# A mixture-of-experts block on eight cores: tokens run straight into the experts, the routing table and its sums in another order, a shorter tail

### Which lines change?

- **Order of stages.** The biases and both convolutions of pair 1, with `RELU` and `TANH`, leave the stretch between `TOKENS` and `LOGITS` (and step 0) and go in front of the tokens. The warming matmuls there become `WARM.1`, `CONV1.1`, `WARM.3` (before `WARM.5`), the single one ahead of `LOGITS` goes; after the expansion of step 0 there are four (before two).
- **LOGITS** of pair 0 starts on the left half of the tokens and waits for the right half in its middle.
- **LATE.** `TOKEN_CENTRE1` one step earlier; `TOKEN_NORMALISE0/1` (`BETWEEN`) of step 2 between the two products of VectorE; `PLACES`, `SHARE`, `FIRST` in step 3 (before 4).
- **Table.** Pair 0 in parts for steps 4; 5; 6-7; 0-1; 2-3 (before 4; 5-7; 0-3), pair 1 in 8; 9-10; 11-12; 13-15 (before 8; 9-10; 11-15). The part 2-3 of pair 0 is sent behind part 11-12 of pair 1.
- **Sums.** `weigh` in steps 8, 9, 11, 12; the three sums go from GpSimd to VectorE, right behind it. `gather`, `untranspose`, `finish_first` two steps later (13, 14, 15).
- **Tail.** The right half first. Step 15's projection goes whole into separate banks (4 right, 2 left); ScalarE copies the sum of bank 5 once step 14 is projected; VectorE adds copy and projection into `last_sum`; each half is transposed once.

```diff
-DISPATCH_PARTS = ((slice(PLAIN, PLAIN + 1), slice(PLAIN + 1, EP), slice(0, PLAIN)), (slice(0, 1), slice(1, 3), slice(3, EP)))
+DISPATCH_PARTS = ((slice(PLAIN, PLAIN + 1), slice(PLAIN + 1, PLAIN + 2), slice(PLAIN + 2, EP), slice(0, 2), slice(2, PLAIN)),
+                  (slice(0, 1), slice(1, 3), slice(3, 5), slice(5, EP)))
-    T_VECTOR.1 RESIDUAL0.0 GATED1.0 KEEP_T_VECTOR.1 POOLED.1 WARM.5 TOKEN_STATS0.0 RESIDUAL1.0 KEEP_POOLED.1
-    TOKEN_AGGREGATE0.0 TOKEN_INVERSE0.0 TOKEN_STATS1.0 TOKEN_AGGREGATE1.0 TOKEN_INVERSE1.0 TOKEN_CENTRE0.0
+    T_VECTOR.1 RESIDUAL0.0 GATED1.0 KEEP_T_VECTOR.1 POOLED.1 CONV2_BIAS.1 CONV1_BIAS.1 WARM.1 TOKEN_STATS0.0 RESIDUAL1.0 KEEP_POOLED.1 CONV1.1 WARM.3
+    TOKEN_AGGREGATE0.0 TOKEN_INVERSE0.0 RELU.1 CONV2.1 TANH.1 TOKEN_STATS1.0 TOKEN_AGGREGATE1.0 TOKEN_INVERSE1.0 TOKEN_CENTRE0.0
-    CONV1_BIAS.1 CONV1.1 RELU.1 WARM.1 LOGITS.0 KEEP_LOGITS.0 TOP.0 PLACES.0 SHARE.0 FIRST.0 WEIGHTS.0
+    LOGITS.0 KEEP_LOGITS.0 TOP.0 PLACES.0 SHARE.0 FIRST.0 WEIGHTS.0
...
+BETWEEN = ("TOKEN_NORMALISE0", "TOKEN_NORMALISE1")
+WEIGH_AT = (8, 9, 11, 12)
-AT_GATHER, AT_UNTRANSPOSE, AT_FINISH = 3, 4, 5
+AT_GATHER, AT_UNTRANSPOSE, AT_FINISH = 5, 6, 7
+TABLE_ORDER = (((0, 0), (0, 1), (0, 2), (0, 3)), ((1, 0), (1, 1), (1, 2), (0, 4), (1, 3)))
...
 # VectorE, weigh(n)
                 nc.vector.tensor_tensor(t_buf[:, n, :], t_buf[:, n, :], disp[:, 0, n, :], ALU.mult).then_inc(weighed, 1)
+                if n:
+                    dve.wait_ge(weighed, n + 1)
+                    if n > 1:
+                        dve.wait_ge(accumulated, n - 1)
+                    nc.vector.tensor_tensor(acc[:, 0, :], acc[:, 0, :] if n > 1 else t_buf[:, 0, :], t_buf[:, n, :], ALU.add).then_inc(accumulated, 1)
...
+            def keep_last(h):
+                dve.wait_ge((sum_left_kept, sum_right_kept)[h], 1)
+                dve.wait_ge(y_last, 2 - h)
+                nc.vector.tensor_tensor(last_sum[:, columns[h]], ps_last[h][:, columns[h]], acc[:, 1, columns[h]], ALU.add).then_inc(last_kept, 1)
...
 # TensorE
                 if n == 0:
-                    warm(2, 1)
+                    warm(4, 1)
...
-            project(STEPS - 1)
-            project_last_right()
-            pe.wait_ge(last_left_kept, 1)
-            pe.wait_ge(o_made, 1)
-            untranspose(bank[6], range(J // 2), acc[:, 1, :]).then_inc(acc_T, 1)
-            pe.wait_ge(sum_right_kept, 1)
-            for i in range(J // 2):
-                nc.tensor.matmul(bank[RIGHT_BANKS[i]][:, 0:C], acc[:, 1, (J // 2 + i) * P:(J // 2 + i + 1) * P], eye[:], start=True, stop=False)
-            pe.wait_ge(last_right_kept, 1)
-            for i in range(J // 2):
-                last = nc.tensor.matmul(bank[RIGHT_BANKS[i]][:, 0:C], last_right[:, i * P:(i + 1) * P], eye[:], start=False, stop=True)
-            last.then_inc(acc_T, 1)
+            for h in (1, 0):
+                project_last(h)
+            for h in (1, 0):
+                pe.wait_ge(last_kept, 2 - h)
+                untranspose(bank[(0, 7)[h]], range(J // 2), last_sum[:, columns[h]]).then_inc(acc_T, 1)
```

More of the change, by code:

```diff
@@ L217, in build, with late @@
         order = stage_order()
-        late = [(name, 1) for name in LATE]
+        def late(n, between):
+            return [(name, 1) for name in LATE if LATE[name] == n and (name in BETWEEN) == between]
         parts = [slice(i * W_EXPERTS, (i + 1) * W_EXPERTS) for i in range(W_PARTS)]
@@ L360, in _ @@
             for n in range(STEPS - 2):
-                for stage, c in late:
-                    if LATE[stage] == n:
-                        stage_of(stage, c)
+                for stage, c in late(n, False):
+                    stage_of(stage, c)
                 if n + 2 >= PLAIN:
                     scale(n + 2)
-                if EP - 1 <= n < EP + PLAIN - 2:
-                    accumulate(n - EP + 2)
         @block.scalar
@@ L446, in silu @@
                         keep_dispatch(AT_DISPATCH.index(n))
+                    if e == 0:
+                        for stage, c in late(n, True):
+                            stage_of(stage, c)
             act.wait_ge(consts, 1)
@@ L645, in _ @@
                 hidden(n, 0)
+                for stage, c in late(n, True):
+                    stage_of(stage, c)
                 hidden(n, 1)
-                for stage, c in late:
-                    if LATE[stage] == n:
-                        stage_of(stage, c)
-                if EP - 2 <= n < EP - 2 + PLAIN:
-                    weigh(n - EP + 2)
+                for stage, c in late(n, False):
+                    stage_of(stage, c)
+                if n in WEIGH_AT:
+                    weigh(WEIGH_AT.index(n))
                 if n - EP == AT_GATHER:
@@ L655, in _ @@
                     finish_first()
-            keep_last_right()
-            for h in range(2):
+            for h in (1, 0):
+                keep_last(h)
+            for h in (1, 0):
                 finish_last(h)
@@ L813, in project, with project_last @@
                     pe.wait_ge(y_kept, PLAIN)
-                first_sum, last_sum = n <= PLAIN or n == EP, n < PLAIN or n in (EP - 1, STEPS - 1)
-                own = columns[0] if n == STEPS - 1 else slice(0, TOK)
+                first_sum, last_sum = n <= PLAIN or n == EP, n < PLAIN or n in (EP - 1, STEPS - 2)
                 for e, part in enumerate(halves[::-1]):
-                    last = nc.tensor.matmul(y_psum(n)[part, own], w3[:, 2 * (n % EP) + e, :], g_buf[:, n % 2, e, own], start=first_sum, stop=last_sum)
+                    last = nc.tensor.matmul(y_psum(n)[part, :], w3[:, 2 * (n % EP) + e, :], g_buf[:, n % 2, e, :], start=first_sum, stop=last_sum)
                 last.then_inc(y_made, 1)
-            def project_last_right():
-                pe.wait_ge(hidden_last, 1)
+            def project_last(h):
+                if h:
+                    pe.wait_ge(hidden_made, 2 * STEPS)
+                else:
+                    pe.wait_ge(hidden_last, 1)
                 for e, part in enumerate(halves[::-1]):
-                    last = nc.tensor.matmul(ps_last[part, columns[1]], w3[:, E - 2 + e, :], g_buf[:, (STEPS - 1) % 2, e, columns[1]], start=True, stop=True)
+                    last = nc.tensor.matmul(ps_last[h][part, columns[h]], w3[:, E - 2 + e, :], g_buf[:, (STEPS - 1) % 2, e, columns[h]], start=True, stop=True)
                 last.then_inc(y_last, 1)
```

69 lines of the change are left out of this document (29 added, 40 removed).

### Where does the old version spend its time?

One profiled execution on the slowest core, in us unless ns is written; L12 is line 12 of the kernel. 1 busy time (PEld: TensorE's weight loads), 2 busy tenths in 40 slices (PEclk: granted clock), 3 DMA queues, 4 the chain that ended last, 5 costly groups with the idle time before them and its releaser, 6 DMA issues. The chain is left out here.

```text
span 87.7 us, 1406 instructions; the slowest of 8 cores (85.1 to 87.7 us)
## 1 busy us (share of the span) xinstructions
PE 75.2 (86%) x442; PEld 35.4 (40%) x442; DVE 48.3 (55%) x184; ACT 31.6 (36%) x83; POOL 29.0 (33%) x55
## 2 busy tenths in 40 slices
PE   0049999979999999969993999999996999999980
PEld 0016478868875533152520233323322226143360
DVE  4588744359315697853676136856760563454640
ACT  6023425240111635545464333353332240533420
POOL 5256120003200300650415902399509993000000
PEclk9999999999999999999999999999999999999998
DMA  1336621810000000369990018989920000010002
GB/s 30 107 93 176 166 64 23 203 25 0 0 0 7 0 0 15 116 182 238 190 220 15 15 62 220 101 93 231 206 60 0 0 0 0 0 60 0 0 0 60
DMA packets 7999, 6.52 MB, mean 74 GB/s; under 512 B 3128, under 2 KB 5944, under 8 KB 7992
## 3 DMA queue, kind: packets, MB, share of 16 engines
q1 hardware_dynamic: 7992, 6.44, 32.9%
HBM read 6.11 MB, written 0.33 MB: 73 GB/s over the span
## 5 line engine op out<-in xcount | busy, mean ns | idle before, releaser
L791 PE MATMUL bank<-xst,w 64*128 64x512 f32 x64 | 33.4, 634 | 0.0
L607 DVE TENSOR_TENSOR g_buf<-s_buf,bank 128x512 f32<-128x512 f32 x31 | 21.3, 688 | 21.3 <-ACT s_buf L444 18.4
L444 ACT ACTIVATE s_buf<-bank 128x512 f32<-128x512 f32 x31 | 18.5, 598 | 26.6 <-PE bank L791 26.5
L797 PE MATMUL bank<-x_d,w 64*128 64x512 f32 x48 | 23.0, 617 | 0.9 <-POOL x_d L356 0.9
L356 POOL TENSOR_TENSOR x_d<-xst,disp 128x512 f32<-128x512 f32 x12 | 15.5, 1311 | 13.6 <-DMA disp<-dispatch 10.6
L817 PE MATMUL bank<-g_buf,w 128*64 128x512 f32 (+1 forms) x64 | 16.8, 604 | 0.0
L791 PEld LDWEIGHTS bank<-xst,w 64*128 64x128 f32 x64 | 11.1, 195 | 10.0 <-DVE g_buf L607 7.3
L797 PEld LDWEIGHTS bank<-x_d,w 64*128 64x128 f32 x48 | 7.6, 186 | 6.4 <-issue 4.7
L797 PE MATMUL bank<-xst,w 64*128 64x512 f32 x16 | 9.2, 692 | 0.0
L817 PEld LDWEIGHTS bank<-g_buf,w 128*64 128x64 f32 x64 | 3.2, 134 | 12.2 <-issue 10.6
L328 POOL TENSOR_TENSOR rstd<-spread,minus_half 128x2 f32<-128x2 f32 x4 | 2.8, 696 | 13.1 <-DVE spread L484 13.0
(11 more groups left out here) (119 smaller groups left out, 86.4 us busy)
## 6 DMA issues: line engine op xcount, KB each, us to landing
disp<-dispatch SPq DMA_DIRECT2D x2, 640.0 KB, 10.5
w<-in_L_ffn_w SPq DMA_DIRECT2D x8, 128.0 KB, 3.5
disp<-dispatch SPq DMA_DIRECT2D x2, 512.0 KB, 9.0
disp<-dispatch SPq DMA_DIRECT2D x2, 384.0 KB, 5.8
w<-in_L_ffn_w SPq DMA_DIRECT2D x1, 512.0 KB, 4.9
disp<-dispatch SPq DMA_DIRECT2D x4, 128.0 KB, 3.0
disp<-dispatch SPq DMA_DIRECT2D x2, 256.0 KB, 4.8
xs<-in_x SPq DMA_DIRECT2D x2, 128.0 KB, 2.1
```

The costliest lines, as they stand in the source:

```text
L444: nc.scalar.activation(s_buf[:, e, :], ps_h1[e][:, :], ACT.Silu).then_inc(silu_done, 1)
L607: nc.vector.tensor_tensor(g_buf[:, n % 2, e, :], s_buf[:, e, :], ps_h2[e][:, :], ALU.mult).then_inc(hidden_made, 1)
L791: nc.tensor.matmul(ps_h1[e][:, :], w12[gate, i, :], xst[gate, q, :], start=True, stop=True).then_inc(h1_made, 1)
L797: nc.tensor.matmul(ps_h2[e][:, :], w12[up, i, :], right, start=True, stop=True).then_inc(h2_made, 1)
```

### What were the times without the change?

| | |
|---|---|
| median of 3 runs (lowest, highest) | 90.13 us (89.82, 90.4) |
| the profiled execution's own time | 89.47 us |
| its span, first to last instruction, slowest core (core 2) | 87.7 us |
| spans of cores 0 to 7 | 85.7, 86.9, 87.7, 87.2, 85.4, 85.7, 85.1, 86.2 us |
| busy, TensorE matmul / VectorE / ScalarE / GpSimd | 75.2 / 48.3 / 31.6 / 29.0 us |
| chain that ended last: PE, DMA, SyncE's queue | 21%, 12%, 4% of the span |

### Did it help?

Run time went down by 5.1%.

The changed kernel takes **85.35 us** in the median of four runs (85.16 to 85.92), against 89.97 for the kernel before beside it (89.68 to 90.4): ratio 0.949, 95% interval 0.943 to 0.956. Forecast were 84.5 us in a range of 82.8 to 86.6. The profiled execution took 85.92 us, the slowest of its four, and 89.47 before: 3.55 less where the sum said 5.27. In some executions, of the kernel before too, cores of one die show a lower granted clock or the time lies over 1.5% above the kernel's fastest; ratios and their intervals leave these out, medians do not.

A forecast was written before the change was run, and what follows sets the result against it. It took the slowest core's TensorE as the bound: steps of 2.93 us, small stages and three holes. Terms of 5.27 us off the 87.7 us span gave 82.4, hence 84.2 to 84.9 in time; forecast 84.5, range 82.8 to 86.6.

The forecast's parts named there:

- Hole 1: TensorE's wait before pair 1's token transposes for the normalised tokens; forecast gain 0.90 us (0.6 to 0.9).
- Hole 2: TensorE's 1.49 us wait before step 5's dispatch transpose for the routing of pair 1; forecast gain 1.16 us.
- Hole 3: Step 11 lasting 4.89 us in place of 2.93, its scaled tokens late; forecast gain 1.96 us.
- Tail: End of the kernel, right half projected first so the last sums come earlier; forecast gain 0.40 us (0 to 0.8).
- Head: Stretch up to step 1: small stages moved ahead of the tokens, earlier clock rise; forecast gain 1.1 us (0.2 to 2.1).
- VectorE in steps 9, 11, 12: Weighting and sum, 1.5 us beside two products in a 2.93 us step, fit; cost 0, or 0.1 to 0.2 a step.
- `dT` 0.25 later at step 9: ScalarE keeps `dT` behind its silu, so step 9's scaling comes later; forecast cost 0.25 us (0 to 0.5).
- Part 13-15 of the table, margin 1.0: This part arrives at 69.0 us against a need at 70.0; cost 0, up to 1.0.
- B: Rival: clock high on every core from the tokens on, 1.0 us more gain, 83.4 us; chance 0.17.
- C: Rival: table becomes the bound, parts 9-10 and 13-15 later and the clock no earlier, 86.5 us; chance 0.15.
- D: Rival: dense run from step 1 to the end lowers the granted clock, so the kernel is slower; chance 0.04.
- E: Rival: no effect on the slowest core, holes filled by other waits, time within 1%; chance 0.04.

The follow-up runs named there:

- routing_late: Changed kernel with `PLACES`, `SHARE` and `FIRST` of pair 1 back in step 4: 86.87 us, 0.969 of the kernel before.
- experiment 5: Changed kernel with one part undone at a time: table 88.91 and 88.18 us, head 86.67, tail 86.21, routing of pair 1 86.87.
- head_as_before: Changed kernel with pair 1's small convolutions and the warming matmuls back in their old places, split `LOGITS` kept: 86.67 us, 0.970 of the kernel before.
- experiment 2: Changed kernel with weighting and sums still on VectorE but in steps 6, 7, 12, 13: 84.96 us, 0.943 of the kernel before.
- Experiment 4: Changed kernel with ScalarE keeping pair 1's transposed dispatch matrix (`dT`) ahead of its silu of step 5: 85.57 us, 0.949 of the kernel before.
- table_as_before: Changed kernel with both pairs' table sent in the parts and order of before: 88.91 and 88.18 us, the two of four runs that count.

### Why was the prediction right, and where it failed?

The time lies in the range, 0.85 us above the forecast. Step by step:

- **Hole 1 (0.90): right,** 1.03 in the stretch. No wait stands ahead of the token transposes.
- **Hole 2 (1.16): right in size,** 1.11 on core 5 and 1.34 on the other seven, and `routing_late` gives it back. With the wait of 0.33 for VectorE's product as what is late next, steps 4 and 5 were forecast at 7.74 - 1.16 = 6.58; they are 6.63 on core 5 and 6.40 on the other seven.
- **Hole 3 (1.96): right,** 1.97, and right that it was the table and not GpSimd's sums. Undone alone it costs more, 2.5 us or above, for the reasons seen in experiment 5.
- **Tail (0.40): right,** 0.40; the two halves' sums and transposes leave one wait of 0.17 us on TensorE.
- **Head (1.1): the term "tokens start 0.3 us later" was mis-sized.** TensorE, core 4, the first matmuls of steps 0 and 1:

```profile
26.56 1.06 PE L800 MATMUL bank<-xst,w 64*128 64x512 f32 x1
...
30.16 0.69 PE L800 MATMUL bank<-xst,w 64*128 64x512 f32 x1
```

  Step 0 was forecast at 26.0. On core 5 the tokens' transposes start at 23.94, 1.15 us later than on the same core before (22.79), and on core 2 at 23.50 against 22.68, 0.82 later. The four small groups took 0.50 (two), 0.31 and 0.41 us, 1.22 and not 0.8 to 1.0. The warming paid too little: runs of two and six records took 0.72 and 1.58 us up to the next group, one run of ten took 2.43. By these three a matmul (two records) costs 0.43, and each run 0.29 besides. So one matmul less, in two runs in place of one, paid 0.13 us and not 0.5. The rise to the high level was forecast for 27.7 on the slowest core; on core 4 the first records are 1.06 us long and those from 28.12 on 0.59, so that part was met there. Core 5, the slowest in the end, was already at the high level when its step 0 started at 27.02: a start 1.0 us later than forecast and a step 0.66 us shorter, two errors that in part cancel. Step 1 came at 30.06 to 30.16 and not at 29.7. From core 2 before to these the gain is 0.66 to 0.76 us; the 1.1 us against `head_as_before` equals the forecast, but its latest core starts step 1 at 31.27 where the kernel before had 30.82, so that agreement is partly luck.
- **VectorE in steps 9, 11, 12: this step failed.** The prediction called it "Cost 0, if the slack is gone 0.1 to 0.2 a step". It measured 0.5 in step 10 and 0.74 in step 12 on core 5, and 0.8 and 1.5 on core 6. The count of busy time was right, as experiment 2 shows: with the instructions at 0.69 each they fit. What failed was to take each at a fixed duration whatever GpSimd does. The sign stood in rows 6: a weighting of 0.77 us where a product takes 0.69, and beside it on GpSimd a scaling of 1.72 us where rows 8 have 1.27. The edit took the three sums out of GpSimd's own queue, where they could not meet a scaling, and put them on VectorE, where they do.

  By the rows, then: a sum that starts with GpSimd's instruction has to wait up to its 1.27 us and then needs its own 0.55 to 0.69, so it takes up to 1.8 (1.64 to 1.81 seen). That is 0.95 to 1.1 us more than assumed, of which the 0.45 of slack covers a part: 0.5 to 0.65 a step. A weighting has two SBUF inputs as well and is held too, on core 5 in step 11 for 1.01 us in place of 0.68, on core 6 for 1.77, which brings step 12 to its 0.74 and 1.5. The Trainium skill (SBUF — State Buffer, SBUF: two separate sides) states the rule: VectorE and GpSimd share a port pair as an exclusive lock, and an operation of VectorE with two SBUF inputs and one of GpSimd that reads SBUF take turns, the one that started first keeping it "for the whole instruction". The trace agrees: each long sum ends 0.55 us behind GpSimd's instruction. The products, with one input in PSUM, stayed at 0.67 to 0.69 on all cores, beside scalings too.
- **`dT` 0.25 later at step 9: the size was off and the cause.** Core 5 lost 0.44 us in step 8, since GpSimd's first scaling of pair 1 ended at 53.65 with the step already begun at 53.26. Experiment 4 shows that the order on ScalarE isn't it. The parts of the table arrive at times that differ by core and by execution: that scaling started between 50.32 and 52.38 us on the eight cores. Why some get it late is **open**; no run here isolates it.
- **Part 13-15 of the table, margin 1.0: right.** No scaling of steps 12 to 15 kept TensorE waiting.
- **The rivals.** B (high level on all cores from the tokens on) didn't come: LOGITS ran at the low level on core 5. C (the table becomes the bound) came only as the 0.44 us of step 8. D (the dense run is too much for the chip) didn't come; its premise was read a little too well, as in the window of rows 12 cores 0, 4, 5 and 6 of the kernel before rested for 0.15 to 0.98 us of the 16.8. TensorE's window on core 5, columns as in rows 12:

```profile
30.00:77.00 47.00, 45.80 (x205) 15.76 (x207) 32.24 (x74) 20.01 (x38) 18.42 (x18) 1.00 0.41 92
```

  In 47 us TensorE was busy for 45.80 at a granted clock of 1.00, and with the sums on GpSimd for 47.85 of 48.00, all eight cores at a mean of 0.994 or more. The steps confirm it without that column, 2.93 us each to the end, and in the four runs of the kernel after no core's mean is below 0.993. The rule of the Trainium skill (TensorE: Matmul & The Clock Gate, Part 1) of which the prediction made 92 us did not bear on these runs; the measurement decides. E (nothing on the slowest core) didn't come either.

So the sum of 5.27 was 1.7 us too good, and about 1.2 of that is VectorE held by GpSimd: 0.5 in step 10 and 0.74 in step 12.

### What carries over to other kernels?

When elementwise work moves between VectorE and GpSimd, do not count its busy time alone: look which instructions have both inputs in SBUF, and lay them where the other engine rests, or keep them on the engine whose work they would meet. In a profile the meeting is seen before the edit is made: the same shape with two durations on one engine, and a stretched one beside it on the other. A step moved to an earlier place should be checked against the transfer that the new place needs too; here steps 4 and 5 took 6.40 us with the earlier routing and the finer table, but 6.83 to 7.87 with the table in its old parts, against 7.74 before the change.

### What did the runs show of the hardware that was not expected?

- A VectorE sum of 128x512 in float32 with both inputs in SBUF takes 0.69 us, and took 1.64 to 1.81 us when it started close behind a multiplication on GpSimd; it ends 0.55 us behind GpSimd's. A pair of small ones (128x64) went from 0.36 to 1.37 us. In turn a scaling of 1.27 us on GpSimd took up to 1.72.
- Eight cores kept TensorE busy for 47 to 48 us at a granted clock of 1.00, with 0.6 to 2.3 us of rest in the kernel after and at most 0.33 with the sums on GpSimd. On one core of `table_as_before` a rest of 1.97 us was followed by a granted clock of 0.50; its step 11 took 7.13 us where the other seven cores took 4.55 to 5.29.
- With the small groups of matmuls inside the warming run step 1 starts at 29.29 to 30.16 us on the eight cores, with the warming unbroken at 28.61 to 31.27. The new head makes the slowest cores 1.1 us earlier and the fastest later; the spread goes from 2.7 to 0.9 us, which counts because the slowest core is the time.
